# First attention: the order of a step's products, and fewer maxima ahead of the first shifted products

**Trace summary.** The page is one execution under the profiler, slowest core; times in us unless marked ns, Lnnn a source line. Parts: engine busy times, 40 slices in busy tenths (PEclk is TensorE's granted clock), DMA queues, the critical chain, the costliest instruction groups (busy, mean ns, idle before and its releaser), DMA issues. The chain is left out here.

```text
span 1069.0 us, 16752 instructions
## 1 busy us (share of the span) xinstructions
PE 868.8 (81%) x4904; PEld 481.7 (45%) x4904; DVE 823.8 (77%) x1880; ACT 679.5 (64%) x1472; POOL 412.8 (39%) x349
## 2 busy tenths in 40 slices
PE   3899999998599999989899999769897978876102
PEld 1677777775222222222222222146666865765101
DVE  5676666678888888887888886249879888947987
ACT  4788778874177777777777777746344874685120
POOL 4487878877250000000000000000377724781885
PEclk9999999999699999999999999969998999998555
DMA  4454542271353334332233330000013532451223
GB/s 149 114 114 114 115 113 71 70 160 42 128 137 66 81 62 80 66 67 66 65 65 65 66 67 2 1 19 1 18 51 88 142 94 48 87 114 51 29 27 98
DMA packets 98386, 80.57 MB, mean 75 GB/s; under 512 B 9650, under 2 KB 94720, under 8 KB 98048
## 3 DMA queue, kind: packets, MB, share of 16 engines
q1 hardware_dynamic: 87040, 71.17, 27.8%
q0 software_dynamic: 11264, 8.43, 4.5%
HBM read 46.13 MB, written 32.85 MB: 74 GB/s over the span
## 5 line engine op out<-in xcount | busy, mean ns | idle before, releaser
L1009 ACT ACTIVATE probs<-banks 128x512 f32<-128x512 f32 x512 | 278.3, 597 | 111.7 <-PE banks L1050 111.6
L931 DVE TENSOR_REDUCE mx<-banks 128x1 f32<-128x512 f32 x480 | 298.1, 681 | 58.1 <-PE banks L1050 57.4
L1050 PE MATMUL banks<-qs,ks 74*128 74x512 bf16 x512 | 166.8, 389 | 14.3 <-ACT probs L1009 4.6
L1431 POOL DMA_INDIRECT x_all<-ys,index x64 | 118.4, 1849 | 77.7 <-DMA ys<-yg 54.9
L566 ACT ACTIVATE w<-banks,C 128x128 f32<-128x128 f32 x384 | 109.6, 373 | 50.5 <-PE banks L646 46.3
L1050 PE MATMUL banks<-probs,vw 128*32 128x512 f32 x1024 | 137.2, 608 | 4.6 <-ACT oT L1015 2.2
L1050 PEld LDWEIGHTS banks<-qs,ks 74*128 74x128 bf16 x512 | 37.1, 96 | 177.7 <-ACT probs L1009 164.0
L900 POOL COPY vw<-v_all 128x512 f32<-128x512 f32 (+1 forms) x8 | 4.9, 611 | 283.4 <-PE banks L1050 280.4
L1418 POOL DMA_INDIRECT xs<-rows,index x64 | 74.1, 1157 | 82.7 <-DVE gate_hi L1545 63.8
L334 POOL TENSOR_TENSOR w<-w 128x512 f32<-128x512 f32 x64 | 81.9, 1280 | 54.0 <-ACT w L566 45.3
L1948 PE MATMUL banks<-w,hid 128*128 (+1 forms) x616 | 78.3, 282 | 15.7 <-ACT hid L1821 15.7
(11 more groups left out here) (240 smaller groups left out, 1691.3 us busy)
## 6 DMA issues: line engine op xcount, KB each, us to landing
ks<-qk_parts SPq DMA_DIRECT2D x48, 192.0 KB
qs<-qk_parts SPq DMA_DIRECT2D x144, 64.0 KB
leading<-lead SPq DMA_DIRECT2D x64, 128.0 KB, 2.4
lead<-leading SPq DMA_DIRECT2D x32, 256.0 KB, 3.0
qk_parts<-lead SPq DMA_DIRECT2D x48, 128.0 KB, 2.4
xs<-zrow SPq DMA_DIRECT2D x10, 580.5 KB, 7.6
xg<-xs SPq DMA_DIRECT2D x22, 258.0 KB, 3.2
ys<-yg SPq DMA_DIRECT2D x22, 256.0 KB, 2.4
```

The lines of the kernel that those rows point to most:

```text
L931: v.tensor_reduce(mx[:, o, at:at + 1], s_bank[slot(S_RING, par, o, u)], AX.X, ALU.max).then_inc(s_free, 1)
L1009: act.activation(probs[:, s % 2, j, :], e_bank[slot(E_RING, par, o, s * QUAD + j)], ACT.Exp, scale=SCALE).then_inc(exp_done, 1)
L1050: return nc.tensor.matmul(out, lhsT, rhs, start=start, stop=stop)
L1431: pool.indirect_dma_start(x_all[:, i * P:(i + 1) * P], None, ys[h][:, :], bass.IndirectOffsetOnAxis(index[:, h, c, k:k + 1], 0), compute_o ...
```

**Timings so far.**

- time, median of 3 runs: 1072.32 us (1070.54 to 1082.1)
- the profiled execution: time, span: 1070.67 us, 1069.0 us
- TensorE products, busy: 868.8 us (81%)
- VectorE, busy: 823.8 us (77%)
- ScalarE, busy: 679.5 us (64%)
- TensorE, busy in 320 to 500 us: 164.19 of 180 us, granted clock 1.00
- VectorE and ScalarE there: 151.13 and 132.72 us

**Computes.**

```python
qkv = (x @ w_qkv).reshape(b, s, 3, N_HEADS, HEAD_DIM)
q, k, v = jnp.moveaxis(qkv, 2, 0)
scores = jnp.einsum('bqhd,bkhd->bhqk', q, k) * SCALE
attn = jax.nn.softmax(scores, axis=-1)
out = jnp.einsum('bhqk,bkhd->bqhd', attn, v).reshape(b, s, d)
return out @ w_proj + b_proj
```

**Modification.**

`ahead` names the groups of rough scores that a step computes: as before three steps ahead, but in the first octet of all the lead-in has two groups in place of three, and step 1 does two. In a step TensorE now does the first pair of shifted products, the rough scores, the second pair, the value products; before it was the rough scores, the first pair, the value products, the second pair. The transposes and the projection stay at the end of the step. A fill goes from VectorE to GpSimd and a cast to ScalarE. The first lines of VectorE's `octet` follow `ahead` in the same way.

```diff
+    def ahead(s, begin):
+        if begin and s < STEPS - LEAD:
+            return [(1, q) for q in ((2,), (3, 4), (5,), (6,), (7,))[s]]
+        return [(1, s + LEAD) if s < STEPS - LEAD else (2, s + LEAD - STEPS)]
...
             def first():
+                pool.memset(mhl[:, :, 2:4, :], 0.0).then_inc(filled, 1)
                 spread(0, 0)
...
-            v.memset(mhl[:, :, 2:4, :], 0.0)
-            v.tensor_copy(identb[:, :], ident[:, :]).then_inc(filled, 1)
...
                 split_maxima(0, 0)
-                for s in range(LEAD):
+                for s in range(LEAD - 1):
                     maxima(0, 0, 1, s)
...
+            act.activation(identb[:, :], ident[:, :], ACT.Copy).then_inc(filled, 1)
             rounds(act, lambda: keep_maxima(0, 0), octet, last)
...
-            pe.wait_ge(filled, 1)
+            pe.wait_ge(filled, 2)
...
                 transpose_maxima(0, 0, mt_free, 0)
-                for s in range(LEAD):
+                for s in range(LEAD - 1):
                     score(0, 0, 1, s)
...
                 for s in range(STEPS):
-                    if s < STEPS - LEAD:
-                        if more1:
-                            score(b + o, (pb + o) % 2, 1 - o, s + LEAD)
-                    elif more2:
-                        score(b + 1, 1 - pb, o, s + LEAD - STEPS)
-                    for js in ((0, 1), (2, 3)):
-                        shifted(b, pb, o, s, js)
-
-                        if js[0] == 0:
-                            if s > 0:
-                                values(b, pb, o, s - 1)
-                            elif not begin:
-                                values(b - 1 + o, (pb + 1 + o) % 2, 1 - o, STEPS - 1)
+                    shifted(b, pb, o, s, (0, 1))
+                    for k, q in ahead(s, begin):
+                        if k == 1 and more1:
+                            score(b + o, (pb + o) % 2, 1 - o, q)
+                        if k == 2 and more2:
+                            score(b + 1, 1 - pb, o, q)
+                    shifted(b, pb, o, s, (2, 3))
+                    if s > 0:
+                        values(b, pb, o, s - 1)
+                    elif not begin:
+                        values(b - 1 + o, (pb + 1 + o) % 2, 1 - o, STEPS - 1)
```

More of the change, by code:

```diff
@@ L978, in octet @@
                 for s in range(STEPS):
-                    for js in ((0, 1), (2, 3)):
-                        if s < STEPS - LEAD:
-                            if more1:
-                                maxima(b + o, (pb + o) % 2, 1 - o, s + LEAD, js)
-                        elif more2:
-                            maxima(b + 1, 1 - pb, o, s + LEAD - STEPS, js)
-                        if js[0] == 0:
[L986 to L991, removed]
+                    for c, (k, q) in enumerate(ahead(s, begin)):
+                        for js in ((0, 1), (2, 3)):
+                            if k == 1 and more1:
+                                maxima(b + o, (pb + o) % 2, 1 - o, q, js)
+                            if k == 2 and more2:
+                                maxima(b + 1, 1 - pb, o, q, js)
+                            if c == 0 and js[0] == 0:
+                                if s == 2 and not begin:
+                                    normalize(b - 1 + o, 3 if o == 0 else 1)
+                                if o == 0 and not begin and s == 4:
+                                    add_input(b - 1)
+                                if s == 7:
+                                    normalize(b, 2 * o)
                     if s == STEPS - LEAD - 1 and more1:
```

**After the run.** Slower: a run takes 0.82% more time than it did.

| | before | after |
|---|---|---|
| time, median of 20 runs each | 1072.5 us (1069.83 to 1082.1) | 1080.47 us (1076.4 to 1087.64) |
| the profiled execution: time, span | 1070.67, 1069.0 us | 1083.84, 1082.1 us |
| first exponential of the attention | 293.08 us | 287.64 us |
| the second sequence's first exponential | 342.34 us | 345.94 us |
| the last sequence's first | 644.78 us | 656.06 us |

The ratio after to before is 1.0082 (95% interval 1.0063 to 1.0101): slower by 8.8 us, 6.8 to 10.8 (the two medians lie 8.0 us apart). The last four rows are starts and ends of the exponentials in the two traces. After the last exponential both need 376 us. So the whole loss lies in the attention, although its first exponential comes 5.4 us earlier.

A forecast was written before the change was run, and what follows sets the result against it. The prediction took the first attention to be bounded by a loop through TensorE and ScalarE, about 2.88 us a step. Net side work in the loop and the shorter lead-in gave 1072 + 16 - 2 = 1086 us, range 1062 to 1102.

The forecast's parts named there:

- the sum said 14: Whole kernel: 16 us of net cost in the attention less 2 us for the lead-in, 1072 + 16 - 2 = 1086 us.
- the band within 1%: Whole kernel's time: within 1% of before, chance 0.25; faster by over 1% had 0.2, slower by over 1% 0.55.
- The plain step stays at 2.88 us: First attention, step without transposes or projection: the loop keeps its members, so the step stays at 2.88 us.
- The side work enters the loop, 4.1 us for each sequence: First attention, TensorE: five groups of transposes at 0.60 and one projection at 1.13 us; 33 us over eight sequences.
- About half of that is not new: First attention: steps already lose 35 us over 128 steps, part of the new cost falls there; net cost 16 us.
- The strongest way to the other side: First attention: late maxima cause the 35 us; VectorE kept fed, steps fall halfway to 2.88 us, 1055 us; faster by over 1%: 0.2.
- The shorter lead-in is worth 2 us: Start of the attention: four maxima products and two small VectorE operations fewer, VectorE still reducing all groups; 2 us gained.

**Why the prediction came out right in direction, and where its sum was off.**

The kernel became slower, as forecast, by 8.8 us (6.8 to 10.8) where the sum said 14. That is 0.82%, in the band within 1%, to which the prediction had given a chance of 0.25; its largest chance, 0.55, was on slower by over 1%. The main cause is the turned order. A step is set by a loop: a pair of shifted products on TensorE, its exponentials on ScalarE, the next pair, the value products. The turned order puts the transposes and the projection (the side work) between the value products and the next pair of shifted products, inside that loop. With the new order in all octets but the first, the kernel took 1076.43 us against 1072.58 (3.3 to 7.0 us more). With the new order and only this side work moved back into TensorE's slack, behind the maxima products (the rough scores), it took 1063.83 us against the changed kernel's 1080.47.

- *The plain step stays at 2.88 us, since the turn leaves the loop's members as they were.* Right: undisturbed plain steps take 2.88 us in the changed kernel too, with 0.72 us of ScalarE idle. With the side work ahead of the maxima products, which is the old order read around the cycle, the time of before came back (1070.71 us, ratio 0.9978, 0.9942 to 1.0013).
- *The side work enters the loop, 4.1 us for each sequence.* Right in kind. A step with transposes takes 3.36 us, with the projection 3.87. Take the seventh of the eight sequences, which no fall of the clock touched in either trace: its steps 1, 2, 3 and 6 stand above 2.88 by 0.48 and 0.49 us (each twice), 0.49 and 0.99, and the transposed maxima add 0.06 twice: 3.5 us. The prediction took a group of transposes at its recorded length of 0.60 us; from its start to the next start it is 0.49. The Trainium skill ("TensorE: Matmul & The Clock Gate", "Step-by-step: what each phase is for") says that matmuls stay in program order and only weight loads are drawn ahead. The trace agrees: the pair stands behind the transposes, at 611.49 after 611.00, while ScalarE idles for 1.20 us.
- *About half of that is not new, since steps already lose time; 16 us net.* This is the term of the sum that was mis-sized: far more than half was not new. Against 16 plain steps (46.1 us), the seventh sequence lost 4.0 us before and 4.6 after. Of the 4.6, 3.5 are the side work, so at most 1.1 us of the old loss is left and at least 2.9 went away. The net price is 0.6 us for this sequence and 2.0 for the last one (47.77 to 49.75 us), whose second half computes no rough scores and so has no late maxima to make up for. Over the last seven sequences it is 6.3 us, in the trace with the new order in all octets but the first.
- *The strongest way to the other side: the old loss comes from late maxima, and maxima products ahead of the transposes would keep VectorE fed.* The loss was real. In the kernel before, side work ahead of the maxima products holds them back, VectorE idles (1.06 us) and then ends late with a normalization in the middle, and the next step waits for a bank (3.44 us). What went away, 2.9 us a sequence or some 20 over seven, is even more than the 17 us of this rival. But in the changed kernel VectorE is not shown to be fed any sooner: it idles for 1.08 us behind the transposes there too, and the next maxima products come later, since the step itself is longer. This fits one and the same delay being paid one step earlier, so that most of the new price replaces the old loss; no run separates that from a gain on VectorE. With the side work behind the maxima products most of both is gone: the seventh sequence took 48.31 us, against 49.87 with the side work ahead of them and 50.67 in the changed kernel.
- *The shorter lead-in is worth 2 us.* Not borne out; the runs lean to a cost. The first exponential came 5.4 us earlier, but ScalarE then waited 3.65 us in the step with two groups of maxima, as VectorE had the same reductions to do. With the new order and the short lead-in in the first octet alone, the kernel was slower by 0.8 to 4.0 us; that run holds a change of order at the octet's end, too, where a step took 4.31 us against 3.44. In its trace the first octet's last step began 32.1 us after VectorE's first operation of the attention; with the new order and three groups in the lead-in it was 31.2 (one execution each).

The two terms missed to opposite sides: 16 us against 5 to 6 for the later octets, and 2 us of gain against a loss in the run on the first octet. So the total came nearer than its parts, and that much is luck.

What stays open is the clock. In the profiled execution of the changed kernel TensorE's granted clock was 0.51 from 298 to 312 us (0.99 before), steps took 4.35 us instead of 2.88, and the second sequence began 3.7 us later after the stage's start. But with the same lead-in it was 0.93 there where only the first octet had the new order, and the kernels with the side work moved into the slack had the steps of 4.35 us in one of two profiled executions. The mean granted clock of every run points to the lead-in: the four kernels with two groups in it average 0.9256 to 0.9267, the three with three groups (the kernel before, the new order in the later octets alone, and the new order everywhere) 0.9309 to 0.9313 on the chip on which these three were run; on the other chip the kernel before stands between, at 0.9285. A difference of 0.0045 over 1075 us is some 10 us more at the lower level, an estimate of 3 us of time by the steps of 4.35 us. This goes with the lead-in but does not say how one leads to the other, and the mean does not say where in the span the clock was low.

**What to carry to other kernels.**

Where two engines hand banks back and forth, look for the loop and for the place in it where an in-order engine waits anyway. In this kernel a group of transposes cost its step nothing there and 0.49 us inside the loop, whatever the busy shares say; the projection and the copy of the attention still cost some 0.5 us each. Within that place, first issue what feeds the other engine and only then the side work: the two positions differed by 1.56 us in a sequence, and the better one beat the kernel before by 0.7%. When a loss is being traded for another one, price both by step lengths, since the idle totals (76.1 and 74.5 us) showed nothing of it.

**What the runs showed of the hardware that was not expected.**

TensorE's clock stayed at the lower level although the engine was recorded busy throughout: 14.00 of 14.00 us from 298 to 312 us, at a granted clock of 0.51, in the changed kernel; in the kernel before it was 0.99 there, with 12.94 us busy in 14. Around 505 us it fell to 0.66 over a stretch of 15 us in which TensorE was busy for 13.85 us; what went ahead of the fall was a wait of 1.00 us for exponentials at the turn of an octet. Steps of the same instructions took 4.35, 4.35 and 4.33 us at the lower level and 2.88, 2.88 and 3.09 at the upper one (the run with the new order in the first octet only): 4.2 us for such a stretch, nearly half of what the whole change did.
